# The attention stage of a conditioned transformer block on one core: a new order of the pair step on all five engines

## The chip, the core and the metric

The program runs on one core of a Trainium2 chip. A core has five engines that run side by side, each through its own list of instructions, and that wait for one another by semaphores: TensorE (PE in the rows; its weight loads are PEld) multiplies matrices, VectorE (DVE), ScalarE (ACT) and GpSimd (POOL) work elementwise, and SyncE (SP) starts transfers. 16 DMA engines move data between the chip's memory (HBM) and the core's SBUF; PE writes its results to PSUM. The metric is the device time of one execution in microseconds, lower is better.

## The reference, cut to what matters

Two blocks run over x of shape (32, 128, 512), all in float32: 32 sequences of 128 tokens with 512 features. The first block is a masked two-branch MLP and a feed-forward MLP, both modulated and gated by a condition. The second is attention and a feed-forward MLP. The change is in the attention part of the second block:

```python
xn = _layernorm(x, ln1_w, ln1_b)
xn = _modulate(xn, shift_a, scale_a)               # per sequence
q = (xn @ wq + bq).reshape(B, S, H, hd)...         # H = 16 heads of hd = 32
k = (xn @ wk + bk)...
v = (xn @ wv + bv)...
scores = jnp.einsum('bhqd,bhkd->bhqk', q, k) / math.sqrt(hd)
attn = jax.nn.softmax(scores, axis=-1)
out = jnp.einsum('bhqk,bhkd->bhqd', attn, v)...
x = residual + (out @ wo + bo)
```

## The kernel before, in words

The program has three phases: an MLP phase (two MLPs), `attention_phase`, and an MLP phase (the last feed-forward). The diff touches only `attention_phase`. Nothing is computed by a planner: the order of each engine's instructions is the order in which its `pair_step(n)` is written.

Attention works on pairs: one pair is two sequences of 128 tokens (its tiles 0 and 1), 16 pairs in all. `pair_step(n)` is one step of a software pipeline in which each engine works on three pairs at once: it does the keys, queries, scores, values and the softmax of tile 0 for pair n; the softmax of tile 1, the weighting of the values and the output projection for pair n-1 (the projection of its tile 1 one step later, as pair n-2); and it normalises, turns, modulates and splits the input of pair n+1. Steps -2 to 17 run; steps 2 to 13 are one loop in the program, the others are written out.

To keep float32 accuracy, each operand of a product is split in a high and a low part, and three products are summed. The high part is written by ACT (`kq_high`, `x_high`, `out_high`, `piece_high`), then the low part by DVE (`kq_low`, `x_low`, `out_low`) or POOL (`piece_low`). Names that matter below:

- PE: `keys_queries(n, u)` (L1276, 12 products of 256 columns, u = 0 to 7, three banks of PSUM in turn), `turn(n+1, tile)` (L1322, transposes the normalised input), `project` and `values` (L1276, 12 products of 512 columns each), `scores` (L1306), `weigh` (L1336). The first of a step, `keys_queries(n, 0)`, waits for both `x_low` of its pair. `turn(n+1, tile)` waits for `normalise(n+1, tile)`. `scores(n, 0)` waits for both `modulate(n+1, tile)`, which put the turned input back to SBUF.
- DVE: `stats` (L1520 to L1525) and `normalise` (L1529) of the next input, `row_max` (L1550), `invert` (L1556), `divide` (L1564, tile 0), `turn_probs` (L1571), `x_low` (L1536), `finish` (L1582, adds the projection to the residual).
- ACT: `exponentials` (L1451, four heads a call, two calls for each half e of the 16 heads), `modulate` (L1416), `x_high` (L1429), `copy_values` (L1436), `out_high` (L1441), `piece_high` (L1458).
- POOL: `negative_max` (L1224), `rstd_of` (L1210), `divide` (L1231, tile 1), `add_bias` (L1218, two SBUF inputs of 512 columns), `piece_low` (L1237, the same size; one 1/16 of half of the next phase's weights in each step), `load_x` and `load_piece` (transfers).
- SP: the probabilities go through HBM to be turned: `store_probs`, then `load_probs`; `load_residual` fetches the input again, `store` writes the result.

The `weigh` of a tile needs its probabilities back, `exponentials(n, tile, e)` needs the store of the half e that was there before.

## Time and profile before

| | us |
|---|---|
| runs shown: median (lowest, highest) | 2005.13 (1999.21, 2006.12) |
| the profiled execution, its own time | 2006.12 |
| its span in the profile | 2004.3 |
| PE busy | 1923.0 (96%) |
| PEld, DVE, ACT, POOL busy | 1591.1, 1204.2, 714.9, 487.5 |
| attention, its first product to the first of the next phase | 774.1 to 1288.2 |

The page's chain of work that ended last lies mostly on the products of the last phase. It does not say what holds attention; the timelines of a period do. A row of a timeline gives start, length, engine, line, what is written and read, the count, and in brackets how long the engine sat idle before and what released it. Rows of the page give for each group the busy time, the mean length and the idle time before it. Of the whole program's 2004.3 us, the profile's time lies 1.8 us under the execution's own time.

### The profile page before, as it was taken

What the parts mean: (1) busy time and instruction counts of PE and PEld (TensorE: products, weight loads), DVE (VectorE), ACT (ScalarE), POOL (GpSimd) and SP (SyncE); (2) the same over time, 40 slices, a digit from 0 to 9 for tenths busy, and PEclk for the clock granted to TensorE, in tenths of its full rate; (3) what the DMA queues carried; (4) which work ended last, traced back from release to release, by engine and by line L of the source; (5) the groups of instructions that cost most, each with busy time, mean ns of one, the idle gap of its engine ahead of it and who ended that gap; (6) DMA issues with size and microseconds to landing.
All of it is one profiled execution on the core that took longest, in us unless ns stands there. A gap on an engine that the chain in (4) does not pass through costs nothing. (4 is left out here: it accounts for less than half of the span.)

```text
span 2004.3 us, 33328 instructions
## 1 busy us (share of the span) xinstructions
PE 1923.0 (96%) x11346; PEld 1591.1 (79%) x11346; DVE 1204.2 (60%) x2028; ACT 714.9 (36%) x2104; POOL 487.5 (24%) x572
## 2 busy tenths in 40 slices
PE   6899999999999998999999999699999999999999
PEld 4678888887878887888888888578888888888887
DVE  6567777767777664777877877464352525345322
ACT  3222233332222332667767777331221212122111
POOL 4223333322222220334434434210010101011100
PEclk9999999999999998999999999799999999999999
DMA  8455444444454441566666666631020201102000
GB/s 294 149 160 175 160 157 150 154 139 143 156 167 163 155 134 50 174 199 210 196 207 204 199 203 205 206 101 59 26 79 6 84 26 58 52 31 75 8 22 21
DMA packets 202320, 258.57 MB, mean 129 GB/s; under 512 B 14124, under 2 KB 126344, under 8 KB 202248
## 3 DMA queue, kind: packets, MB, share of 16 engines
q1 hardware_dynamic: 188008, 214.59, 32.2%
q0 software_dynamic: 12080, 38.87, 7.1%
q10 hardware_dynamic: 2160, 4.20, 0.6%
q8 instruction: 38, 0.62, 0.1%
q14 instruction: 34, 0.28, 0.0%
HBM read 166.38 MB, written 91.23 MB: 129 GB/s over the span
## 5 line engine op out<-in xcount | busy, mean ns | idle before, releaser
L617 PE MATMUL mlp_y<-weights,mlp_h 128*128 128x512 f32 x1536 | 380.3, 398 | 14.0 <-DVE mlp_h L854 11.7
L617 PE MATMUL ffn_y<-weights,ffn_h 128*128 128x512 f32 x1536 | 377.6, 395 | 4.0 <-DVE ffn_h L854 4.0
L594 PE MATMUL mlp_m<-xn,weights 128*128 128x512 f32 x1536 | 371.9, 393 | 5.6 <-DVE xn L842 5.6
L594 PE MATMUL ffn_m<-xn,weights 128*128 128x512 f32 x1536 | 369.2, 390 | 2.3 <-PEq L145 2.3
L617 PEld LDWEIGHTS mlp_y<-weights,mlp_h 128*128 128x128 f32 x1536 | 289.3, 189 | 86.3 <-issue 9.2
L617 PEld LDWEIGHTS ffn_y<-weights,ffn_h 128*128 128x128 f32 x1536 | 288.1, 188 | 74.0 <-DVE ffn_h L854 5.7
L594 PEld LDWEIGHTS mlp_m<-xn,weights 128*128 128x128 f32 x1536 | 290.7, 190 | 69.9 <-DVE xn L842 6.0
L594 PEld LDWEIGHTS ffn_m<-xn,weights 128*128 128x128 f32 x1536 | 288.3, 188 | 65.0 <-issue 3.0
L730 ACT ACTIVATE ffn_g<-ffn_m,vecs 128x512 f32<-128x512 f32 x128 | 88.0, 688 | 545.5 <-PE ffn_m L594 540.4
L852 DVE CAST ffn_h<-ffn_g 128x512 fp32r<-128x512 f32 x128 | 57.6, 450 | 373.6 <-ACT ffn_g L730 372.8
L730 ACT ACTIVATE mlp_g<-mlp_m,vecs 128x512 f32<-128x512 f32 x128 | 87.9, 686 | 379.6 <-PE mlp_m L594 372.0
L1276 PE MATMUL att_banks<-xn,weights 128*128 128x256 f32 x1536 | 190.1, 286 | 16.0 <-DVE xn L1536 9.7
L1276 PEld LDWEIGHTS att_banks<-xn,weights 128*128 128x128 f32 x1536 | 186.8, 193 | 18.6 <-DVE xn L1536 11.8
L1276 PE MATMUL att_banks<-weights,xn 128*128 128x512 f32 x780 | 194.8, 407 | 3.1 <-DVE xn L1576 3.1
L1451 ACT ACTIVATE att_probs<-att_s,att_negmax 128x128 f32<-128x128 f32 x512 | 180.3, 381 | 8.5 <-POOL att_negmax L1224 5.7
L1276 PEld LDWEIGHTS att_banks<-weights,xn 128*128 128x128 f32 x780 | 149.9, 196 | 37.9 <-issue 6.7
L722 ACT ACTIVATE mlp_xmod<-mlp_xmod,mod_tables 128x128 f32<-128x128 f32 x248 | 102.4, 483 | 141.5 <-DMA mlp_xmod<-turned_squares 141.3
L471 POOL TENSOR_TENSOR ffn_rstd<-ffn_var_eps,neg_half 128x1 f32<-128x1 f32 x28 | 16.9, 604 | 506.2 <-issue 406.6
L1451 ACT ACTIVATION_READ_ACCUMULATOR att_probs<-att_s,att_negmax 128x1 f32 x512 | 113.9, 223 | 0.0
L486 POOL TENSOR_TENSOR x_tiles<-x_tiles,mlp_bias 128x512 f32<-128x512 f32 x64 | 91.8, 1435 | 63.5 <-DMA mlp_bias<-gate_bias_rows 60.7
L854 DVE TENSOR_TENSOR mlp_h<-mlp_g,mlp_h 128x512 fp32r<-128x512 f32 x128 | 99.1, 774 | 4.4
L852 DVE CAST mlp_h<-mlp_g 128x512 fp32r<-128x512 f32 x128 | 61.1, 477 | 60.9 <-ACT mlp_g L730 60.3
(126 smaller groups left out, 1984.9 us busy)
## 6 DMA issues: line engine op xcount, KB each, us to landing
turned_probs<-att_probs SPq DMA_DIRECT2D x64, 512.0 KB, 3.7
x_tiles<-x SPq DMA_DIRECT2D x98, 256.0 KB, 3.5
x<-x_tiles SPq DMA_DIRECT2D x96, 256.0 KB, 3.5
mlp_bias<-gate_bias_rows POOLq DMA_DIRECT2D x64, 256.0 KB, 4.1
probsT_room<-turned_probs SPq DMA_DIRECT2D x64, 256.0 KB, 4.2
x_tiles<-turned_probs SPq DMA_DIRECT2D x64, 256.0 KB, 3.8
turned_squares<-mlp_xhat SPq DMA_DIRECT2D x62, 256.0 KB, 3.1
mlp_xmod<-turned_squares SPq DMA_DIRECT2D x62, 256.0 KB, 2.9
```

The source lines that it names most:

```text
L471: nc.gpsimd.tensor_tensor(rstd[:, tile:tile + 1], var_eps[:, tile:tile + 1], sh.neg_half[:, 0:1], ALU.pow).then_inc(rstd_done, 1)
L486: nc.gpsimd.tensor_tensor(xt, xt, bias[:, :], ALU.add).then_inc(bias_added, 1)
L594: last = nc.tensor.matmul(m1_ps[:, c % 2, :], st.tiles[0](a, k, c), xn[:, parity, b, k, :], start=s == 0, stop=s == len(steps) - 1)
L617: last = nc.tensor.matmul(y_ps[:, tile, :], h[:, c % 2, a, tile * P:(tile + 1) * P], st.tiles[1](b, c), start=c == 0 and s == 0, stop=c == ...
L722: last = nc.scalar.activation(target, source, ACT.Identity, bias=sh.tables[:, st.table, 1, k, bass.ds(row, 1)], scale=sh.tables[:, st.tabl ...
L730: nc.scalar.activation(g[:, :], m1_ps[:, c % 2, :], st.func, bias=st.bias1(c)).then_inc(act_done, 1)
L852: nc.vector.tensor_copy(h[:, c % 2, HI, :], g[:, :]).then_inc(hhi_done, 1)
L854: nc.vector.tensor_tensor(h[:, c % 2, LO, :], g[:, :], f32(h[:, c % 2, HI, :]), ALU.subtract).then_inc(h_ready, 1)
L1276: last = nc.tensor.matmul(out, lhs, rhs, start=s == 0, stop=s == len(steps) - 1)
L1451: last = nc.scalar.activation(probs[:, e, :, at, :], s_ps[:, head, :].rearrange("p (i c) -> p c i", c=NSQ), ACT.Exp, bias=negmax[:, head:h ...
```

## The change

The instructions stay the same in number and kind but for one wait; their order in `pair_step` is changed on all five engines.

- POOL: `piece_low` moves from the end of the step to behind the second `divide`, and works a step earlier (pair n instead of n-1); `load_piece` likewise. The first `rstd_of` moves ahead of the first `divide`. Both `add_bias` of a pair now stand together at the end of the step; before, the one of tile 1 came a step later, behind the second `divide`.
- ACT: `piece_high` moves to the start of the step. `x_high(n+1, 1)` moves behind the last `exponentials` and `copy_values(n, 0)`. `out_high(n-1, 1)` moves from the next step's start to this step's end, and the second `copy_values` loses its own wait for `out_done`, since the `out_high` ahead of it waits for the same. Keys, queries, exponentials and `modulate` are interleaved anew.
- DVE: `row_max(n-1, 1, 1)` comes one `kq_low` earlier, `normalise` and `stats` of the two tiles are spread over the `kq_low`, `turn_probs(n, 0, 0)` moves ahead of `x_low(n+1, 0)`, and `out_low(n-1, 1)` moves to the end of the step.
- PE: `turn(n+1, 0)` stands ahead of `keys_queries(n, 7)`.
- SP: stores and loads of the probabilities come ahead of the stores of results, the two `load_residual` behind the last `load_probs`.

What DVE has in a row in the middle of one turn of the loop, before (L1529 is `normalise`, L1543 `kq_low`, L1556 `invert`, L1571 `turn_probs`):

```order
L1520 BN_STATS att_bn<-x_tiles 128x6
L1521 REGISTER_ALU
L1523 BN_AGGR att_mv<-att_bn 128x2
L1525 TENSOR_SCALAR att_var_eps<-att_mv 128x1
L1529 TENSOR_SCALAR x_tiles<-x_tiles,att_mv,att_rstd 128x512
L1555 REGISTER_ALU
L1556 RECIPROCAL att_inv<-att_rowsum 128x8
L1529 TENSOR_SCALAR x_tiles<-x_tiles,att_mv,att_rstd 128x512
L1542 REGISTER_ALU
L1543 SCALAR_TENSOR_TENSOR xn<-att_banks,vecs,xn 128x256
L1571 STREAM_TRANSPOSE att_probs<-att_probs 128x1024
```

And of the change (L1534 is now `normalise`, L1548 `kq_low`, L1561 `invert`, L1576 `turn_probs`):

```order
L1534 TENSOR_SCALAR x_tiles<-x_tiles,att_mv,att_rstd 128x512
L1525 BN_STATS att_bn<-x_tiles 128x6
L1526 REGISTER_ALU
L1528 BN_AGGR att_mv<-att_bn 128x2
L1530 TENSOR_SCALAR att_var_eps<-att_mv 128x1
L1547 REGISTER_ALU
L1548 SCALAR_TENSOR_TENSOR xn<-att_banks,vecs,xn 128x256
L1560 REGISTER_ALU
L1561 RECIPROCAL att_inv<-att_rowsum 128x8
L1547 REGISTER_ALU
L1548 SCALAR_TENSOR_TENSOR xn<-att_banks,vecs,xn 128x256
L1534 TENSOR_SCALAR x_tiles<-x_tiles,att_mv,att_rstd 128x512
```

The second `normalise` stood right behind the second `invert`; now a `kq_low` stands between them.

What POOL has in one turn before, from the first `negative_max` of a pair (L1224 is `negative_max`, L1218 `add_bias`, L1237 `piece_low`, L1231 `divide`, L1210 `rstd_of`):

```order
L1224 TENSOR_SCALAR att_negmax<-att_smax 128x8 x2
L1218 TENSOR_TENSOR x_tiles<-x_tiles,att_bo 128x512
L1203 DMA x_tiles<-x 128x512
L1237 TENSOR_TENSOR weights<-att_stage,weights 128x512
L1224 TENSOR_SCALAR att_negmax<-att_smax 128x8
L1203 DMA x_tiles<-x 128x512
L1224 TENSOR_SCALAR att_negmax<-att_smax 128x8
L1231 TENSOR_TENSOR att_probs<-att_probs,att_inv 128x8x4x32
L1210 TENSOR_TENSOR att_rstd<-att_var_eps,neg_half 128x1 x2
L1231 TENSOR_TENSOR att_probs<-att_probs,att_inv 128x8x4x32
L1218 TENSOR_TENSOR x_tiles<-x_tiles,att_bo 128x512
```

And of the change (L1226 `negative_max`, L1220 `add_bias`, L1239 `piece_low`, L1233 `divide`, L1212 `rstd_of`):

```order
L1226 TENSOR_SCALAR att_negmax<-att_smax 128x8
L1205 DMA x_tiles<-x 128x512
L1220 TENSOR_TENSOR x_tiles<-x_tiles,att_bo 128x512 x2
L1226 TENSOR_SCALAR att_negmax<-att_smax 128x8
L1205 DMA x_tiles<-x 128x512
L1226 TENSOR_SCALAR att_negmax<-att_smax 128x8
L1212 TENSOR_TENSOR att_rstd<-att_var_eps,neg_half 128x1
L1233 TENSOR_TENSOR att_probs<-att_probs,att_inv 128x8x4x32
L1212 TENSOR_TENSOR att_rstd<-att_var_eps,neg_half 128x1
L1233 TENSOR_TENSOR att_probs<-att_probs,att_inv 128x8x4x32
L1239 TENSOR_TENSOR weights<-att_stage,weights 128x512
```

Behind the `load_x` of the next tile 0, where one `piece_low` stood, two `add_bias` of the same size now stand in a row.

The diff:

```diff
--- before.py
+++ after.py
@@ -1168,20 +1168,22 @@
                 sp.dma_start(bo_bc[:, :], bo.rearrange("(a n) -> a n", a=1).to_broadcast([P, D])).then_inc(const_loaded, 16)
 
             def pair_step(n):
+                if is_pair(n - 1):
+                    store_probs(n - 1, 0, 1)
+                    load_probs(n - 1, 0, 0)
                 if is_pair(n - 2):
                     store(n - 2, 0)
-                    load_residual(n - 2, 1)
-                if is_pair(n - 1):
-                    store_probs(n - 1, 0, 1)
-                    load_probs(n - 1, 0, 0)
+                if is_pair(n - 1):
                     load_probs(n - 1, 0, 1)
-                    load_residual(n - 1, 0)
                     store_probs(n - 1, 1, 0)
                     store_probs(n - 1, 1, 1)
-                    load_probs(n - 1, 1, 0)
-                    load_probs(n - 1, 1, 1)
                 if is_pair(n - 2):
                     store(n - 2, 1)
+                if is_pair(n - 1):
+                    load_probs(n - 1, 1, 0)
+                    load_residual(n - 1, 0)
+                    load_probs(n - 1, 1, 1)
+                    load_residual(n - 1, 1)
                 if is_pair(n):
                     store_probs(n, 0, 0)
 
@@ -1249,25 +1251,26 @@
                     load_x(n + 1, 1)
                 if is_pair(n - 1):
                     negative_max(n - 1, 1, 1)
+                if is_turned(n + 1):
+                    rstd_of(n + 1, 0)
+                if is_pair(n - 1):
                     divide(n - 1, 0)
                 if is_turned(n + 1):
-                    rstd_of(n + 1, 0)
                     rstd_of(n + 1, 1)
                 if is_pair(n - 1):
                     divide(n - 1, 1)
-                if is_pair(n - 2):
-                    add_bias(n - 2, 1)
-                if is_pair(n - 1):
-                    load_piece(n - 1)
-                if is_pair(n):
+                if is_pair(n):
+                    piece_low(n)
                     negative_max(n, 0, 0)
+                if is_pair(n + 1):
+                    load_piece(n + 1)
+                if is_pair(n):
                     negative_max(n, 0, 1)
-                if is_pair(n - 1):
-                    add_bias(n - 1, 0)
                 if is_turned(n + 2):
                     load_x(n + 2, 0)
                 if is_pair(n - 1):
-                    piece_low(n - 1)
+                    add_bias(n - 1, 0)
+                    add_bias(n - 1, 1)
 
         @block.tensor
         def _(pe):
@@ -1367,9 +1370,11 @@
                     keys_queries(n, 4)
                     keys_queries(n, 5)
                     keys_queries(n, 6)
+                if is_turned(n + 1):
+                    turn(n + 1, 0)
+                if is_pair(n):
                     keys_queries(n, 7)
                 if is_turned(n + 1):
-                    turn(n + 1, 0)
                     turn(n + 1, 1)
                 if is_pair(n - 2):
                     project(n - 2, 1)
@@ -1431,8 +1436,6 @@
             def copy_values(n, tile):
 
                 act.wait_ge(v_done, TPP * n + tile + 1)
-                if not is_first(n):
-                    act.wait_ge(out_done, TPP * (n - 1) + tile + 1)
                 nc.scalar.activation(v[:, tile, :], value_bank(tile), ACT.Copy).then_inc(v_ready, 1)
 
             def out_high(n, tile):
@@ -1464,9 +1467,8 @@
 
             def pair_step(n):
                 if is_pair(n):
+                    piece_high(n)
                     kq_high(n, 0)
-                if is_pair(n - 2):
-                    out_high(n - 2, 1)
                 if is_pair(n - 1):
                     exponentials(n - 1, 1, 0, FIRST_HEADS)
                 if is_pair(n):
@@ -1476,18 +1478,20 @@
                     exponentials(n - 1, 1, 0, LAST_HEADS)
                 if is_pair(n):
                     kq_high(n, 3)
+                if is_pair(n - 1):
+                    exponentials(n - 1, 1, 1, FIRST_HEADS)
+                if is_pair(n):
                     kq_high(n, 4)
                 if is_pair(n - 1):
-                    exponentials(n - 1, 1, 1, FIRST_HEADS)
+                    exponentials(n - 1, 1, 1, LAST_HEADS)
                 if is_pair(n):
                     kq_high(n, 5)
-                if is_pair(n - 1):
-                    exponentials(n - 1, 1, 1, LAST_HEADS)
-                if is_pair(n):
                     kq_high(n, 6)
+                if is_turned(n + 1):
+                    modulate(n + 1, 0)
+                if is_pair(n):
                     kq_high(n, 7)
                 if is_turned(n + 1):
-                    modulate(n + 1, 0)
                     modulate(n + 1, 1)
                 if is_pair(n - 1):
                     out_high(n - 1, 0)
@@ -1497,12 +1501,13 @@
                     exponentials(n, 0, 1, FIRST_HEADS)
                 if is_turned(n + 1):
                     x_high(n + 1, 0)
-                    x_high(n + 1, 1)
                 if is_pair(n):
                     exponentials(n, 0, 1, LAST_HEADS)
                     copy_values(n, 0)
-                if is_pair(n - 1):
-                    piece_high(n - 1)
+                if is_turned(n + 1):
+                    x_high(n + 1, 1)
+                if is_pair(n - 1):
+                    out_high(n - 1, 1)
                 if is_pair(n):
                     copy_values(n, 1)
 
@@ -1600,30 +1605,29 @@
                     turn_probs(n - 1, 0, 1)
                 if is_pair(n):
                     kq_low(n, 0)
+                if is_pair(n - 1):
+                    row_max(n - 1, 1, 1)
+                if is_pair(n):
+                    kq_low(n, 1)
                 if is_turned(n + 1):
                     stats(n + 1, 0)
                 if is_pair(n):
-                    kq_low(n, 1)
-                if is_pair(n - 1):
-                    row_max(n - 1, 1, 1)
-                if is_pair(n):
                     kq_low(n, 2)
                 if is_pair(n - 1):
                     invert(n - 1, 1, 0)
-                if is_pair(n - 2):
-                    out_low(n - 2, 1)
                 if is_pair(n):
                     kq_low(n, 3)
+                if is_turned(n + 1):
+                    normalise(n + 1, 0)
+                    stats(n + 1, 1)
+                if is_pair(n):
                     kq_low(n, 4)
-                if is_turned(n + 1):
-                    stats(n + 1, 1)
-                    normalise(n + 1, 0)
                 if is_pair(n - 1):
                     invert(n - 1, 1, 1)
+                if is_pair(n):
+                    kq_low(n, 5)
                 if is_turned(n + 1):
                     normalise(n + 1, 1)
-                if is_pair(n):
-                    kq_low(n, 5)
                 if is_pair(n - 1):
                     turn_probs(n - 1, 1, 0)
                 if is_pair(n):
@@ -1635,15 +1639,15 @@
                     finish(n - 2, 1)
                 if is_pair(n):
                     row_max(n, 0, 0)
+                if is_pair(n - 1):
+                    out_low(n - 1, 0)
+                if is_pair(n):
                     row_max(n, 0, 1)
-                if is_pair(n - 1):
-                    out_low(n - 1, 0)
-                if is_pair(n):
                     divide(n, 0)
+                    turn_probs(n, 0, 0)
                 if is_turned(n + 1):
                     x_low(n + 1, 0)
                 if is_pair(n):
-                    turn_probs(n, 0, 0)
                     divide(n, 1)
                 if is_turned(n + 1):
                     x_low(n + 1, 1)
@@ -1651,6 +1655,8 @@
                     finish(n - 1, 0)
                 if is_first(n):
                     add_value_bias()
+                if is_pair(n - 1):
+                    out_low(n - 1, 1)
 
             schedule(dve, first, pair_step)
```

## Rows read from the trace of the kernel before

**Rows 1.** window of attention: stretch, us, busy PE PEld DVE ACT POOL, clock, DMA.

```profile
774.00:1254.00 480.00, 462.48 (x4904) 412.08 (x4904) 363.48 (x565) 336.13 (x1358) 180.09 (x216) 0.98 0.60 191
```

**Rows 2.** waits of TensorE inside attention, 830 to 1240 us (total, times, longest).

```profile
PE att_banks L1276 <- DVE xn L1536: 9.2, 14, 0.7
PE att_s L1306 <- ACT x_tiles L1416: 2.4, 12, 0.2
```

**Rows 3.** timeline of PE, one period (start, length, line, names, count, idle).

```profile
985.37 1.56 PE L1306 MATMUL att_s<-xn 32*128 32x128 f32 x48
987.59 11.78 PE L1276 MATMUL att_banks<-xn,weights 128*128 128x256 f32 x96 [0.66 <-DVE xn L1536]
999.21 1.03 PE L1322 MATMUL att_s<-ident,x_tiles 128*128 128x128 f32 x8
1000.00 2.99 PE L1276 MATMUL att_banks<-weights,xn 128*128 128x512 f32 x12
1003.19 1.56 PE L1306 MATMUL att_s<-xn 32*128 32x128 f32 x48 [0.20 <-ACT x_tiles L1416]
```

**Rows 4.** timeline of DVE at the end of that period.

```profile
982.47 0.69 DVE L1536 TENSOR_TENSOR xn<-x_tiles,xn 128x512 fp32r<-128x512 f32 x1 [1.40 <-ACT xn L1429]
984.38 0.20 DVE L1556 RECIPROCAL att_inv<-att_rowsum 128x8 f32<-128x8 f32 x1
984.62 1.23 DVE L1564 TENSOR_TENSOR att_probs<-att_probs,att_inv 128x1024 f32<-128x1024 f32 x1
985.76 1.77 DVE L1536 TENSOR_TENSOR xn<-x_tiles,xn 128x512 fp32r<-128x512 f32 x1
```

**Rows 5.** timeline of POOL at the same place.

```profile
983.46 0.58 POOL L1203 DMA_DIRECT2D x_tiles<-x  x1 [4.42 <-DVE xn L1536]
985.45 1.54 POOL L1237 TENSOR_TENSOR weights<-att_stage,weights 128x512 fp32r<-128x512 f32 x1 [1.40 <-ACT weights L1458]
```

**Rows 6.** timeline of ACT at the same place.

```profile
981.81 1.16 ACT L1429 ACTIVATE xn<-x_tiles 128x512 fp32r<-128x512 f32 x2 [0.83 <-PE att_banks L1276]
982.87 0.35 ACT L1451 ACTIVATE att_probs<-att_s,att_negmax 128x128 f32<-128x128 f32 x1
```

**Rows 7.** line view of `add_bias`: lengths min/median/max in ns.

```profile
L1218 POOL TENSOR_TENSOR x_tiles<-x_tiles,att_bo x32: 1272/1291/1297, 826.4 to 1281.2; 128x512 f32<-128x512 f32 x32
```

**Rows 8.** timelines of DVE and POOL in the last stage.

```profile
1307.64 1.72 DVE L827 TENSOR_SCALAR ffn_xhat<-x_tiles,ffn_mv,ffn_rstd 128x512 f32<-128x512 f32 x1 [0.66 <-POOL ffn_rstd L471]
...
1307.58 1.28 POOL L480 TENSOR_TENSOR x_tiles<-x_tiles,ffn_bias 128x512 f32<-128x512 f32 x1
```

**Rows 9.** timelines of DVE and POOL in the first half of a period.

```profile
998.75 0.20 DVE L1556 RECIPROCAL att_inv<-att_rowsum 128x8 f32<-128x8 f32 x1 [1.10 <-ACT att_probs L1451]
998.87 0.50 DVE L1529 TENSOR_SCALAR x_tiles<-x_tiles,att_mv,att_rstd 128x512 f32<-128x512 f32 x1
...
994.40 1.90 POOL L1231 TENSOR_TENSOR att_probs<-att_probs,att_inv 128x1024 f32<-128x1024 f32 x1 [0.34 <-DVE att_inv L1556]
999.03 2.09 POOL L1231 TENSOR_TENSOR att_probs<-att_probs,att_inv 128x1024 f32<-128x1024 f32 x1 [0.98 <-DVE att_inv L1556]
```

**Rows 10.** the page, DMA issues: count, KB each, median us to landing.

```profile
turned_probs<-att_probs SPq DMA_DIRECT2D x64, 512.0 KB, 3.7
```

**Rows 11.** timelines of SP and ACT: the stored probabilities and who waits.

```profile
990.51 0.32 SPq L1141 DMA_DIRECT2D turned_probs<-att_probs  x1
994.87 0.91 SPq L1153 DMA_DIRECT2D x_tiles<-turned_probs  x2
...
995.46 0.36 ACT L1451 ACTIVATE att_probs<-att_s,att_negmax 128x128 f32<-128x128 f32 x1
```

**Rows 12.** timeline of PE, then windows: the first pair and the drain.

```profile
791.07 2.33 PE L1306 MATMUL att_s<-xn 32*128 32x128 f32 x48 [2.64 <-ACT x_tiles L1416]
...
791.00:802.00 11.00, 10.93 (x75) 9.12 (x76) 3.79 (x4) 5.93 (x26) 0.41 (x2) 0.69 0.01 1
1270.00:1278.00 8.00, 4.78 (x55) 3.37 (x57) 3.27 (x5) 2.15 (x4) 1.44 (x1) 1.00 0.74 233
```

10 lines of the change are left out of this document (5 added, 5 removed).

## The prediction

> **What bounds the kernel now.** The window of attention comes first [rows 1]: PE is busy 462.5 of 480 us there, so about 17 us of idle time is all that a new order can win inside, and the rest of the program is not touched. Then the waits of PE [rows 2]: two kinds repeat in every pair, 0.66 us for the second `x_low` (9.2 us in 14 times) and 0.20 for `modulate` (2.4 in 12). Then one period of PE's timeline [rows 3]. Call S the first `keys_queries` product, 987.59. From S: the 96 products end and the turns start at +11.62 (so 1.45 for each of the eight), the turns take 0.79, `project` starts at +12.41, `scores` of tile 0 at +15.60. The period of 29.7 closes with `scores` of tile 1, 2.22 before the next S (985.37). PE waits on engines that have idle time themselves, so what counts is when each delivers.
>
> Why `x_low` is late stands in DVE's rows: the first takes 0.69, the second 1.77 [rows 4]. POOL's `piece_low` starts at 985.45 and takes 1.54 [rows 5], where an operation of its size takes 1.29 [rows 7]. Read together: POOL stood from 985.45 to 985.70 behind `divide` of DVE (which ends by the record at 985.85, so it lets go 0.15 before its end), ran to 986.99, and `x_low` could begin its 0.69 at 986.84 (again 0.15 before), ending at 987.53. Operations of DVE and POOL that both read SBUF this way exclude each other, and the one that already waits goes next. That is not limited to two inputs: in the last stage L827, a subtract-and-multiply of 128x512 like `normalise`, took 1.72 where a POOL addition began 0.06 us ahead of it; the addition ended at 1308.86, L827 at 1309.36, 0.65 after POOL let go [rows 8].
>
> The page "SBUF — State Buffer" of the Trainium skill, section "Who interferes with whom", has this as a rule: the shared port pair is taken for a whole instruction, and issue order decides who blocks. By that rule, too, moving `piece_low` helps only if nothing of POOL takes its place. Rows 4, 5 and 8 agree with it.
>
> **The end of a period.** The change takes `piece_low` (1.54) away from there. Alone, that would free `x_low` at once: 1.08 us earlier, and PE's 0.66 would go (with `scores` itself ending about 0.5 before S). But behind `load_x` two `add_bias` of 1.29 now stand. `load_residual` is issued behind the first `load_probs`, some 6 us ahead, so they don't wait for data. When do they start? Count from the first `x_high`, t = 981.81 [rows 6]. POOL's `load_x` starts at t+1.65 and takes 0.58 [rows 5]; with 0.03 to the next instruction, `add_bias` starts at t+2.26. DVE's second `divide` needs the last exponentials: before, these start behind both `x_high` (982.87, t+1.06), and `invert` follows 1.51 after, `divide` 0.24 after that [rows 4, 6]; now only one `x_high` of 0.53 stands ahead, so `divide` is ready at t+0.53+1.51+0.24 = t+2.28. That is a race over 0.02 us, and the rows of other pairs repeat within 0.01.
> - POOL first: `add_bias` 984.07 to 985.36, `divide` from 985.21 to 986.44, the second `add_bias` (already waiting) 986.29 to 987.58, `x_low` 987.43 to 988.12, next S at 988.18 where it was 987.59: +0.59 a pair.
> - DVE first: `divide` 984.09 to 985.32, `add_bias` 985.17 to 986.46, `x_low` 986.31 to 987.00, S at 987.06: -0.53.
>
> I take POOL first, since it is ready first by the rows. The second `x_high`, now behind `copy_values`, is done by about 984.8, and the last `copy_values` by 986.6; neither decides.
>
> **The middle of a period.** Before, the second `normalise` stood right behind the second `invert`: 998.75 and 998.87, ahead of POOL's `divide` at 999.03, which lost 0.19 to it (2.09 against 1.90) [rows 9]. Now a `kq_low` stands between. POOL's `divide` starts 0.28 after `invert` starts. `kq_low` waits for `kq_high`, which ACT does behind the exponentials that `invert` waits for, so `normalise` is ready about 0.75 after `invert`: always after POOL. It is then held until 0.15 before `divide`'s end. `invert` itself: those exponentials wait for the store of the half before. The store is issued at S+2.92 and was through before the load at S+7.28 [rows 11]; its median to landing is 3.7 [rows 10]. Now one `out_low` (about 0.6) stands ahead on DVE, so it is issued at S+3.52 and lands between S+7.2 and S+7.9. From the start of these exponentials (S+7.87 before) [rows 11] to `invert` (998.75, S+11.16) it is 3.29, so `invert` is at S+10.5 to S+11.2, POOL's `divide` at 0.28 more, `normalise` from 1.75 after that, 0.50 long, its end S+13.0 to S+13.7. PE wants to turn tile 1 at S+12.0 (seven and one `keys_queries`, 11.62, and half the turns, 0.4). So it stalls 1.0 to 1.7, and `scores` follow the turn by 0.4 and `project` by 2.8: S+16.3 to S+16.9 against S+15.60. Of the stall, 0.39 is paid by the wait for `modulate`, which goes. Net +0.7 to +1.35 a pair; I take +0.95.
>
> The first `normalise` meets POOL's first `divide` in the same way, but PE turns tile 0 only at S+10.2 and it ends near S+9.2: hidden by `keys_queries`, with 1 us to spare.
>
> **Edges.** The first pair: PE stands 2.64 us for the two `modulate` [rows 12]; the first of them now lies beside `keys_queries(n, 7)`, about -0.8 (from 0 to -1.4). In the second pair both effects of that kind cancel to +0.2. In the drain the `out_low` on DVE puts the last exponentials 0.6 later. Clock: behind that idle 2.64 the granted clock was 0.69 in the mean over 11 us, a stretch at the 1.2 GHz level between stretches at 2.4, which is 0.31 x 11 = 3.4 us lost; a window of 8 us in the drain, with PE busy 4.78, stayed at 1.00 [rows 12]. The new idle of 1.8 is nearer to the stands there, so I take -3.4 for the clock, with 0 as the other end.
>
> **Hidden or nothing:** the removed wait of `copy_values` (its `out_high` waits instead), the new places of `piece_high` and `load_piece` (ACT stands idle 3 us at S; the piece is fetched a step ahead), `row_max` one place earlier, SP's new order. `load_probs` of the second half gets one residual load of 256 KB ahead, under 1 us, where its `weigh` comes 8 us later. `piece_low` behind `divide` now runs beside `turn_probs` and `kq_low`, which in this trace were not lengthened by a POOL operation.
>
> **Sum.** 14 pairs by 0.95 = 13.3; 15 ends by 0.59 = 8.9; edges -0.8 + 0.2 + 0.6 - 3.4 = -3.4. Together +18.8 on the profiled execution's 2006.1 (span 2004.3 and 1.8 around it). That execution lies 1.0 above the median of 2005.1, so the forecast is 2023.9, **2024** us.
>
> **Rivals.**
> - *DVE wins the race at the end* (for: 0.02 us is less than I can trust, and a wait may cost POOL a little; against: the rows). Then 13.3 - 8.0 - 3.4 = +2, 2007 us, from 2000 to 2014. 25%.
> - *Neither queue forms: the faster side.* Place: the second `normalise`. If `invert` and `kq_low` come late enough together, or `normalise` is not held by POOL at all, turns are on time and `scores` start at S+15.3: -0.3 a pair, -4.3 in all. With DVE first as well, -4.3 - 8.0 - 3.4 = -15.7, 1990 us. It decides at 0.28 us, the lead of POOL's `divide`; against it stands L827's 1.72. The two together 14%.
> - *`normalise` is free but POOL wins the race:* -4.3 + 8.9 - 3.4 = +1, 2006 us. 8%.
> - *The clock falls in each pair*, since PE now stands twice, 1.25 and 1 to 1.7. 3.4 us each as in the first pair, by 14, on top: near 2070 us. Against it, stands of 0.66 and 1.5 were seen at a clock of 1.00. 6%.
>
> **Numbers.** The forecast case has 47%, alone from 2014 to 2034. The range [1996, 2036] leaves out the faster case and the clock, 20%. Under 0.5% (10 us) a measurement of this kernel can't be told from no change, its three runs lying 7 us apart. Slower than that: 47% + 6% + 4% of the others = 57%. Within it: 27%. Faster: 14% and 2% from the first rival = 16%.
>
> **What would show it.** In a middle pair: `x_low` of tile 1 at about 1.8 us or more and the idle before `keys_queries` 1.2 (POOL first) or none (DVE first); DVE's `divide` at 2.3 instead of 1.23 (POOL first); the second `normalise` at 1.7 to 2.2 instead of 0.50, and a wait of PE at the turns for it of 1 us or more; the wait for `modulate` gone. The period would read 31.2 instead of 29.7. I am wrong if the second `normalise` stays at 0.5, or if `x_low` is 0.69.

## The result and the profile after

| | before | after |
|---|---|---|
| median, us (lowest to highest, runs) | 2003.57 (1999.21 to 2006.12, 4) | 2033.73 (2031.88 to 2036.63, 4) |
| the profiled execution, its own time | 2006.12 | 2031.38 |
| its span | 2004.3 | 2029.6 |
| attention, first product to the first of the next phase | 514.1 | 542.4 |

The ratio is 1.0152, 95% interval [1.014, 1.0166]: the change makes the kernel slower by 30 us. The forecast was 2024 in [1996, 2036], so the direction came out as said, and so did both queues of VectorE behind GpSimd, but one step at the end of a period failed and the size was 10 us short. The rest of the program differs by -3.0 us between the two profiled executions, in a phase that the change doesn't touch; everything else lies in attention.

The window of attention after the change, with the columns of [rows 1]; below it the first `keys_queries` of two pairs, one with the clock at full and one without, and one microsecond of the latter:

```profile
774.00:1254.00 480.00, 446.58 (x4640) 395.50 (x4640) 403.79 (x540) 321.45 (x1293) 164.69 (x208) 0.97 0.55 181
896.12:906.50 10.38, 10.38 (x86) 10.38 (x87) 10.01 (x18) 7.69 (x37) 3.41 (x5) 1.00 0.60 185
927.57:939.40 11.83, 11.83 (x86) 11.83 (x87) 10.26 (x18) 8.06 (x38) 3.58 (x6) 0.86 0.57 177
928.60:929.60 1.00, 1.00 (x6) 1.00 (x6) 1.00 (x2) 0.00 (x0) 0.00 (x0) 0.50 0.00 0
```

PE is busy 446.6 us of 480 where it was 462.5, and DVE's busy time grew from 363 to 404 although fewer of its operations fall into the window (540 for 565): the 40 us are time in which an operation of DVE had begun by its record and stood still. The waits of PE in the same window (total, times, longest) answer to [rows 2]:

```profile
PE att_banks L1279 <- DVE xn L1541: 19.8, 14, 1.4
PE att_s L1325 <- DVE x_tiles L1534: 9.5, 14, 0.7
PE att_s L1309 <- ACT x_tiles L1421: 1.7, 1, 1.7
```

The wait for `x_low` (L1541) is 1.41 a pair instead of 0.66, a new one of 0.68 for `normalise` (L1534) stands at the second turn, and the 0.20 for `modulate` is gone from the middle pairs. One period of PE's timeline, S = 896.12, against [rows 3]:

```profile
893.15 1.56 PE L1309 MATMUL att_s<-xn 32*128 32x128 f32 x48
896.12 10.33 PE L1279 MATMUL att_banks<-xn,weights 128*128 128x256 f32 x84 [1.41 <-DVE xn L1541]
906.29 0.60 PE L1325 MATMUL att_s<-ident,x_tiles 128*128 128x128 f32 x4
...
909.34 0.66 PE L1325 MATMUL att_s<-ident,x_tiles 128*128 128x128 f32 x4 [0.67 <-DVE x_tiles L1534]
...
912.70 1.56 PE L1309 MATMUL att_s<-xn 32*128 32x128 f32 x48
```

`scores` of tile 0 start at S+16.58 (before: S+15.60), and from the last `scores` to the next S it is 2.97 (before: 2.22). The period is 31.4 instead of 29.7. DVE's timeline at the end of the period before S and in its middle, against [rows 4, 9]:

```profile
891.89 3.58 DVE L1569 TENSOR_TENSOR att_probs<-att_probs,att_inv 128x1024 f32<-128x1024 f32 x1
895.39 0.68 DVE L1541 TENSOR_TENSOR xn<-x_tiles,xn 128x512 fp32r<-128x512 f32 x1
...
907.06 0.48 DVE L1548 SCALAR_TENSOR_TENSOR xn<-att_banks,vecs,xn 128x256 fp32r<-128x256 f32 x1
907.46 1.83 DVE L1534 TENSOR_SCALAR x_tiles<-x_tiles,att_mv,att_rstd 128x512 f32<-128x512 f32 x1
```

And POOL's at the same two places, against [rows 5, 9]:

```profile
891.24 0.59 POOL L1205 DMA_DIRECT2D x_tiles<-x  x1 [4.61 <-DVE xn L1541]
891.86 2.52 POOL L1220 TENSOR_TENSOR x_tiles<-x_tiles,att_bo 128x512 f32<-128x512 f32 x2
...
907.11 1.90 POOL L1233 TENSOR_TENSOR att_probs<-att_probs,att_inv 128x1024 f32<-128x1024 f32 x1
908.96 1.46 POOL L1239 TENSOR_TENSOR weights<-att_stage,weights 128x512 fp32r<-128x512 f32 x1
```

The middle is as forecast: `divide` of POOL at 907.11 is ahead of the second `normalise` by 0.35, and `normalise` reads 1.83 where its work is 0.50. It got in between `divide` and `piece_low` (it ends at 909.29, where `divide` ends at 909.01), and `piece_low`, which follows without a pause, reads 1.46 where an operation of its size takes 1.29. The end is not as forecast: POOL was first by 0.03 us, but DVE's `divide` reads 3.58, not 2.3. It began when both `add_bias` were through (894.38 less 0.15, plus its 1.23, is 895.46), and `x_low` behind it was not held at all, 0.68.

### The profile page after: what moved, and what is told of

It is laid out like the page before. It is cut to its first block and busy times, and to the rows that moved or that the text cites. A ratio compares the mean times of both kernels' runs of the same rounds, so it can differ in the third digit from the quotient of the medians.

```text
span 2029.6 us, 33285 instructions
## 1 busy us (share of the span) xinstructions
PE 1933.4 (95%) x11346; PEld 1597.9 (79%) x11346; DVE 1268.1 (62%) x2028; ACT 715.7 (35%) x2104; POOL 477.7 (24%) x572
## 3 DMA queue, kind: packets, MB, share of 16 engines
q1 hardware_dynamic: 188008, 214.59, 31.4%
## 5 line engine op out<-in xcount | busy, mean ns | idle before, releaser
L1279 PE MATMUL att_banks<-xn,weights 128*128 128x256 f32 x1536 | 199.9, 292 | 27.0 <-DVE xn L1541 19.8
L1279 PEld LDWEIGHTS att_banks<-xn,weights 128*128 128x128 f32 x1536 | 193.4, 198 | 32.1 <-DVE xn L1541 22.0
```

Of the source, the lines that this page charges most:

```text
L1279: last = nc.tensor.matmul(out, lhs, rhs, start=s == 0, stop=s == len(steps) - 1)
```

## The experiments

Each time stands beside runs of the kernel before on the same chip (medians 2001.7 to 2003.8). Gains and losses are differences from those runs, beside which the change stands at +30. Twelve kernels ran. "Gap" is the time from the start of the last `scores` to the next S, 2.22 before and 2.97 after; without any wait it is 1.49 (e2).

**e1: the second `normalise` ahead of POOL's `divide`.** On DVE, with the first `normalise` behind the `stats` of tile 1 as well:

```diff
                 if is_turned(n + 1):
-                    normalise(n + 1, 0)
                     stats(n + 1, 1)
+                    normalise(n + 1, 0)
...
                 if is_pair(n - 1):
                     invert(n - 1, 1, 1)
-                if is_pair(n):
-                    kq_low(n, 5)
                 if is_turned(n + 1):
                     normalise(n + 1, 1)
+                if is_pair(n):
+                    kq_low(n, 5)
```

> The changed kernel with only DVE's middle altered: stats of tile 1 ahead of the first normalise, and the second normalise right behind the second invert, ahead of kq_low 5. Theory (the lock): normalise then starts about 0.15 us ahead of POOL's second divide and takes 0.5 instead of 1.83; the wait of PE at the turn of tile 1 (0.68) goes, scores start at S+15.2 to 15.4 instead of S+16.56, the period falls from 31.42 to about 30.1, 14 pairs by 1.3 = 18 us less than the changed kernel (2033.7), so about 2015. Rival (the turn is late because too much work stands ahead of normalise on DVE, whoever holds the ports): the same work stands ahead, so the turn stays 0.7 late and the time stays near 2033. The end of the period (2.97 from the last scores to the next S) stays in both.

Measured: 2015.5 us, ratio 1.0061 [1.0044, 1.0078]. DVE and POOL in the middle of a pair:

```profile
1025.18 0.49 DVE L1534 TENSOR_SCALAR x_tiles<-x_tiles,att_mv,att_rstd 128x512 f32<-128x512 f32 x1
...
1025.34 2.09 POOL L1233 TENSOR_TENSOR att_probs<-att_probs,att_inv 128x1024 f32<-128x1024 f32 x1 [1.05 <-DVE att_inv L1561]
```

The order of DVE in the middle was the cause (two things moved, the `stats` and the `kq_low`, and no run takes them apart): `normalise` is ahead of POOL by 0.16 and reads 0.49 again, POOL's `divide` pays 0.19 (2.09), the wait at the turns is gone, `scores` start at S+15.33, the period is 30.2. The term of the middle is worth 18 us of the 30.

**e2: both `add_bias` behind DVE's `divide`.** On POOL:

```diff
                 if is_pair(n - 1):
+                    if is_pair(n):
+                        pool.wait_ge(dve_divided, 2 * n + 2)
                     add_bias(n - 1, 0)
                     add_bias(n - 1, 1)
```

> The changed kernel with one more wait on POOL: add_bias starts only when DVE's second divide is done. Theory (POOL wins the race by 0.03 us and its two add_bias hold divide): divide takes 1.23 instead of 3.58, x_low of tile 1 follows it back to back and ends 2.3 us earlier, PE starts the next pair 1.55 to 1.7 after the last scores instead of 2.97: 1.3 less in each of 15 ends, about 2014 us. Rival (add_bias only shifts: it now waits behind divide, is first in line and holds x_low in its stead, as piece_low did in the kernel before): x_low takes 1.9, the gap stays near 2.2, about 2022 us. Second rival (finish then waits for add_bias and delays row_max and all behind it): the gap closes but the turn or the scores come later by as much, about 2033.

Measured: 2011.0 us, ratio 1.0042 [1.0026, 1.0059]. DVE and POOL at the end of a pair:

```profile
1009.65 1.23 DVE L1571 TENSOR_TENSOR att_probs<-att_probs,att_inv 128x1024 f32<-128x1024 f32 x1
1010.79 0.69 DVE L1543 TENSOR_TENSOR xn<-x_tiles,xn 128x512 fp32r<-128x512 f32 x1
1012.72 0.69 DVE L1589 TENSOR_TENSOR x_tiles<-att_banks,x_tiles 128x512 f32<-128x512 f32 x1 [1.25 <-POOL x_tiles L1220]
...
1010.96 2.90 POOL L1220 TENSOR_TENSOR x_tiles<-x_tiles,att_bo 128x512 f32<-128x512 f32 x2 [1.37 <-DVE att_probs L1571]
```

`divide` 1.23, `x_low` 0.69, no wait of PE at S: gap 1.49. `finish` waits 1.25 for its late bias. The end of the period is worth 23 us, more than its own 0.75 x 14, because with the gap at 1.49 S no longer waits at all; and no pair shows a lowered clock. A part is given back: the period is 30.40, where 31.42 less the 1.48 of the gap would be 29.94; PE now waits 0.34 a pair for a `kq_low` of DVE (4.8 us in 14 times between 830 and 1240 us).

**e3: e1 and e2 together.**

> Both edits of the two runs before it. Theory: the gains add, since one lies in the middle and one at the end of a period: period 28.8, 2033.7 - 18 - 19 = 1997 us, and the four stretches at the lower clock of the changed kernel (1.5 us each) go as PE no longer stands, so 1990 to 1997, faster than the kernel before (2003.6). Rival (one hides the other, or the clock does not depend on the idle time): 2003 to 2015.

Measured: 1988.5 us, ratio 0.9928 [0.9911, 0.9945], period 28.91; from 830 to 1240 us the waits view shows no wait of PE at all. With both queues taken away, the changed kernel beats the one before by 15 us.

**e4: a transfer's issue between the two additions.** On POOL:

```diff
-                if is_pair(n + 1):
-                    load_piece(n + 1)
...
                 if is_pair(n - 1):
                     add_bias(n - 1, 0)
+                if is_pair(n + 1):
+                    load_piece(n + 1)
+                if is_pair(n - 1):
                     add_bias(n - 1, 1)
```

> The changed kernel with load_piece (a transfer issued by POOL, about 0.6 us) between the two add_bias. Theory of the prediction (an operation that waits goes next as soon as the other engine has a gap): divide gets its turn behind the first add_bias and takes 2.3 to 2.4 instead of 3.58, then the second add_bias holds x_low instead (1.8 to 2.0); the gap from the last scores to the next S falls only from 2.97 to 2.8, within 3 us of the changed kernel in all. Rival (POOL keeps the ports until its list of additions is through, whatever lies between): divide stays at 3.6 or gets longer.

Measured: 2047.4 us (two runs), ratio 1.0219 [1.0198, 1.0239]. DVE, then POOL:

```profile
994.76 4.17 DVE L1570 TENSOR_TENSOR att_probs<-att_probs,att_inv 128x1024 f32<-128x1024 f32 x1
...
994.76 1.30 POOL L1220 TENSOR_TENSOR x_tiles<-x_tiles,att_bo 128x512 f32<-128x512 f32 x1
995.98 0.56 POOL L1245 DMA_DIRECT2D att_stage<-in_L_cond_w_dram  x1
996.56 1.28 POOL L1220 TENSOR_TENSOR x_tiles<-x_tiles,att_bo 128x512 f32<-128x512 f32 x1
```

My theory fell: for 0.6 us POOL only issued a transfer, and `divide` did not get in; it waited for all three, 4.17. This is the rival's case, and it is 14 us slower still.

**e5: `divide` arrives later.** `turn_probs(n, 0, 0)` behind the first `x_low` again, so that the tie of 0.03 us becomes a clear lead of POOL.

```diff
                     divide(n, 0)
-                    turn_probs(n, 0, 0)
                 if is_turned(n + 1):
                     x_low(n + 1, 0)
                 if is_pair(n):
+                    turn_probs(n, 0, 0)
                     divide(n, 1)
```

> The changed kernel with one DVE operation moved back: turn_probs of the first half stands behind the first x_low again, so that DVE's second divide arrives about 0.6 us behind the start of POOL's first add_bias instead of 0.03 (turn_probs, 1.25 us, now ends near t+0.6 where t is the addition's start). It asks what a DVE operation waits for that meets two POOL additions in a row. Theory A, POOL keeps the ports as long as its next operation can start at once: divide begins only at the end of the second addition, so its record reads about 3.0 instead of 3.58, it ends where it did, x_low stays 0.68, and the gap between the last scores and the next keys_queries stays near 2.97; total 2034 within 3. Rival B, it was the tie of 0.03 us (both ask at the same moment, and POOL's second operation was already there): with 0.6 us of lead divide waits for one addition only, its record reads 1.8, x_low is then held by the second addition (about 1.8 us), and the gap is some 0.2 shorter or equal. The record of divide, 3.0 against 1.8, tells them apart; the total hardly does.

Measured: 2035.4 us, ratio 1.0152 [1.0136, 1.0167]. DVE, then POOL:

```profile
1025.02 3.27 DVE L1569 TENSOR_TENSOR att_probs<-att_probs,att_inv 128x1024 f32<-128x1024 f32 x1
...
1024.67 2.53 POOL L1220 TENSOR_TENSOR x_tiles<-x_tiles,att_bo 128x512 f32<-128x512 f32 x2
```

The lead was 0.35, not 0.6, but the reading is clear: with one addition `divide` would read 2.0; it reads 3.27 and ends with 1.23 behind the second (1027.20 less 0.15, plus 1.23, is 1028.28). Theory A; the tie was not the reason.

**e6: the piece alone.** The kernel before, with `piece_high`, `piece_low` and `load_piece` where the change has them and all else as it was.

```diff
+                    piece_low(n)
                     negative_max(n, 0, 0)
+                if is_pair(n + 1):
+                    load_piece(n + 1)
...
                     load_x(n + 2, 0)
-                if is_pair(n - 1):
-                    piece_low(n - 1)
```

> The kernel before with one part of the change alone: piece_high at the head of ACT's step, piece_low right behind POOL's second divide and load_piece of the next pair behind the first negative_max, as in the changed kernel; everything else as before. Theory: the 1.54 us of piece_low that held the second x_low (1.77) is away from the end of the period and nothing takes its place, x_low reads 0.69, the 0.66 us that PE waits for it goes, and the period is about 29.1 instead of 29.72: 15 periods by 0.55 to 0.7 are 8 to 10 us, so 1993 to 1996. Rival: piece_low in its new place (about S+15.3) holds DVE's or delays POOL's negative_max and so the exponentials behind the first scores, or piece_high delays kq_high: then another wait appears and the time is within 4 us of before, 1999 to 2007.

Measured: 1992.9 us, ratio 0.9941 [0.9928, 0.9955]. PE from the last `scores` of one pair to the first of the next:

```profile
980.94 1.56 PE L1306 MATMUL att_s<-xn 32*128 32x128 f32 x48
982.43 11.78 PE L1276 MATMUL att_banks<-xn,weights 128*128 128x256 f32 x96
...
997.97 1.56 PE L1306 MATMUL att_s<-xn 32*128 32x128 f32 x48
```

Gap 1.49, period 28.94, and the wait for `modulate` doesn't appear any more. The piece's path alone gains 10.9 us, by the mechanism that the prediction gave for it; nothing takes its place.

**e7: additions ahead of `load_x`.** e1, and on POOL:

```diff
+                if is_pair(n - 1):
+                    add_bias(n - 1, 0)
+                    add_bias(n - 1, 1)
                 if is_turned(n + 2):
                     load_x(n + 2, 0)
-                if is_pair(n - 1):
-                    add_bias(n - 1, 0)
-                    add_bias(n - 1, 1)
```

> The changed kernel with normalise placed as in e1, and POOL's two add_bias ahead of load_x(n+2, 0) instead of behind it. They need no wait on DVE then: they start right behind negative_max, some 1.0 us ahead of DVE's first divide, and are over long before the second. Theory A (POOL keeps the ports over both additions): the first divide of 1.22 us reads about 2.6, its turn_probs and the first x_low move 1.3 later, but DVE stood idle 0.70 and PE has 1.5 us of cover, so the second x_low still arrives in time: period 28.9 to 29.1, 1987 to 1992 in all. Rival B (one addition at a time, the waiting one goes next): the first divide reads about 1.4 and the second addition 2.4; then the exponentials' stores are earlier, same total. Rival C: the 1.3 us is not covered, PE waits at keys_queries again, 2000 or more.

Measured: 1992.0 us, ratio 0.9937 [0.9921, 0.9952]. The time came as expected, the way there did not. DVE, then POOL:

```profile
1003.50 1.22 DVE L1569 TENSOR_TENSOR att_probs<-att_probs,att_inv 128x1024 f32<-128x1024 f32 x1
1004.65 1.77 DVE L1541 TENSOR_TENSOR xn<-x_tiles,xn 128x512 fp32r<-128x512 f32 x1
...
1001.31 1.29 POOL L1220 TENSOR_TENSOR x_tiles<-x_tiles,att_bo 128x512 f32<-128x512 f32 x1 [3.05 <-DMA x_tiles<-x]
1003.66 2.21 POOL L1220 TENSOR_TENSOR x_tiles<-x_tiles,att_bo 128x512 f32<-128x512 f32 x1 [1.06 <-DMA x_tiles<-x]
```

The residual tiles arrive only at 1001.31 and 1003.66, so the additions stand apart and this run can't say what a first `divide` would wait for. Here POOL came second (held by `divide` until 1004.57), and then DVE's `x_low` got in right after that one addition, ahead of POOL's `load_x`.

**e8: POOL's waits for the data ahead of both additions.**

```diff
                 xt = residual[:, tile, :]
-                pool.wait_ge(residual_loaded[tile], 16 * (n + 1))
...
                 if is_pair(n - 1):
+                    pool.wait_ge(residual_loaded[0], 16 * n)
+                    pool.wait_ge(residual_loaded[1], 16 * n)
                     add_bias(n - 1, 0)
                     add_bias(n - 1, 1)
```

> The changed kernel with POOL's two waits for the residual tiles (long fulfilled) both ahead of the first add_bias, so that nothing at all stands between the two additions, as between those of the last stage, where DVE's operations got in after every single addition. Rival B (the wait between the additions is what let POOL ask again first): DVE's divide now waits for one addition only and reads 2.3, x_low about 1.8, as the prediction had it. Theory A (the waits are no part of it): divide stays at 3.6 and x_low at 0.68. The total moves by less than 5 us either way.

Measured in one run: 2015.6 us. DVE, then POOL, in a middle pair, and then `divide` and the additions of a later one:

```profile
1013.25 1.23 DVE L1570 TENSOR_TENSOR att_probs<-att_probs,att_inv 128x1024 f32<-128x1024 f32 x1
1014.39 1.78 DVE L1542 TENSOR_TENSOR xn<-x_tiles,xn 128x512 fp32r<-128x512 f32 x1
...
1012.61 0.60 POOL L1205 DMA_DIRECT2D x_tiles<-x  x1 [4.61 <-DVE xn L1542]
1013.33 3.99 POOL L1219 TENSOR_TENSOR x_tiles<-x_tiles,att_bo 128x512 f32<-128x512 f32 x2
...
1225.65 2.37 DVE L1570 TENSOR_TENSOR att_probs<-att_probs,att_inv 128x1024 f32<-128x1024 f32 x1
...
1225.62 3.52 POOL L1219 TENSOR_TENSOR x_tiles<-x_tiles,att_bo 128x512 f32<-128x512 f32 x2
```

The waits were not long fulfilled, against what I had written: the second residual tile lands late. In 12 of the 15 pairs the first addition starts 0.11 to 1.35 us behind `load_x` (0.12 in the pair shown), and in ten of them the trace names that transfer; in the other three, with the same two waits, it starts 0.03 behind as after the change. So in 12 pairs DVE's `divide` was first, by 0.08 us in the pair shown, and 17 us came back. This is the recorded rival "DVE wins the race" with its signature: `divide` 1.23, gap 1.71 (-0.51 against 2.22, the forecast said -0.53). `x_low` is held by one addition, and gets in ahead of the second. The three pairs in which POOL was first do put the question that the run was made for, with no wait between the additions, and they answer it both ways: `divide` is held over both in two of them (3.58 and 3.60, at 830.76 and 1073.58) and gets in behind the first in one (2.37, at 1225.65).

**e9: `divide` in two halves.** Whether the waiting operation's size kept it out.

```diff
-                nc.vector.tensor_tensor(half, half, inv[:, heads].unsqueeze(2).unsqueeze(3).to_broadcast([P, HALF, NSQ, SQ]),
-                                        ALU.mult).then_inc(dve_divided, 1)
+                quarter = HALF // 2
+                for at in (0, quarter):
+                    part = half[:, at:at + quarter, :, :]
+                    last = nc.vector.tensor_tensor(part, part, inv[:, HALF * e + at:HALF * e + at + quarter].unsqueeze(2).unsqueeze(3).to_broadcast([P, quarter, NSQ, SQ]),
+                                                   ALU.mult)
+                last.then_inc(dve_divided, 1)
```

> The changed kernel with each DVE divide issued as two operations of four heads (128x512) instead of one of eight (128x1024). It asks whether it was the size or shape of the waiting operation that kept it out: the operations that got in between POOL's additions in the last stage were all 128x512. Rival C (the shape decides): the first half (0.65) is let in behind the first addition and reads about 1.9, the second half is held by the second addition. Theory A (any DVE operation that asks at that moment is out for both additions): the first half reads about 3.0, the second 0.65, x_low 0.68. The total is 2 to 4 us above the changed kernel for the added instructions, less if the halves get in.

Measured in one run: 2034.4 us. The two halves together read 3.67, `x_low` 0.68, the wait of PE at S 1.50. Neither half got in between, in any of 15 pairs; the size of the waiting operation is not what kept it out.

**e10: the second addition waits for the first.**

```diff
                 if n == 0 and tile == 0:
                     pool.wait_ge(bo_ready, 1)
+                if tile:
+                    pool.wait_ge(bias_added, TPP * n + 1)
```

> The changed kernel where the second add_bias waits for the semaphore of the first, so that POOL cannot have it ready when the first ends. Theory A (POOL keeps the ports because its next operation is ready at once): DVE's divide gets in behind the first addition and reads about 2.3 (less the 0.15 to 0.2 by which the start shifts), the second addition reads 2.3 and holds x_low to about 1.8: the gap between scores and keys_queries is 2.8 instead of 2.97, the total 2029 to 2035. Rival D (DVE gets in only once POOL has waited for DVE or stands idle for longer than that, as the 0.5 us of a transfer's issue between the additions didn't let it in): divide stays at 3.6 or more and the gap at 3.0 to 3.2, total 2034 to 2040.

Measured: 2028.0 us, ratio 1.0126 [1.0109, 1.0143]. DVE, then POOL:

```profile
1018.86 2.37 DVE L1571 TENSOR_TENSOR att_probs<-att_probs,att_inv 128x1024 f32<-128x1024 f32 x1
1021.15 1.75 DVE L1543 TENSOR_TENSOR xn<-x_tiles,xn 128x512 fp32r<-128x512 f32 x1
...
1018.84 3.52 POOL L1222 TENSOR_TENSOR x_tiles<-x_tiles,att_bo 128x512 f32<-128x512 f32 x2
```

One wait on POOL's own semaphore lets DVE in behind the first addition: 2.37 and 1.75, gap 2.84, idle before S 1.26. These are the forecast's 2.3, 1.8, +0.59 (measured +0.62) and 1.2. Attention takes 538.0 us where it takes 542.4 after the change: the missed step cost about 4 us, one stretch at the lower clock fewer (1.2) included. In the totals, against the runs before on each chip, it is 4 us too, with intervals that overlap.

**e11: the waits ahead of `load_x`**, to keep POOL's lead and have nothing between the additions.

```diff
                 xt = residual[:, tile, :]
-                pool.wait_ge(residual_loaded[tile], 16 * (n + 1))
...
+                if is_pair(n - 1):
+                    pool.wait_ge(residual_loaded[0], 16 * n)
+                    pool.wait_ge(residual_loaded[1], 16 * n)
                 if is_turned(n + 2):
                     load_x(n + 2, 0)
```

> The changed kernel with POOL's two waits for the residual tiles ahead of load_x(n+2, 0), so that nothing stands between load_x and the first add_bias (which keeps its lead over DVE's divide, unlike in e8) and nothing between the two additions. Rival B (it is the wait between the additions that kept DVE out): divide reads 2.3, x_low 1.8, gap about 2.8 and total about 2028, as in e10. Theory A (POOL keeps the ports over operations that follow one another directly, wait or no wait): divide 3.6, x_low 0.68, gap 2.97, 2031 to 2036. If the race is lost again (divide 1.23), it is 2015 as in e8 and tells nothing on this.

Measured: 2020.3 us, ratio 1.0082 [1.0066, 1.0097], and the four runs are 11 us apart. DVE, then POOL:

```profile
1019.60 1.23 DVE L1571 TENSOR_TENSOR att_probs<-att_probs,att_inv 128x1024 f32<-128x1024 f32 x1
1020.74 3.30 DVE L1543 TENSOR_TENSOR xn<-x_tiles,xn 128x512 fp32r<-128x512 f32 x1
...
1020.36 0.59 POOL L1205 DMA_DIRECT2D x_tiles<-x  x1 [6.01 <-DMA x_tiles<-x]
1020.98 2.50 POOL L1219 TENSOR_TENSOR x_tiles<-x_tiles,att_bo 128x512 f32<-128x512 f32 x2
```

`load_x` now stood behind the residual's arrival (6.01 idle) and came late in some pairs; there `x_low` met the additions instead of `divide`. It was held over both in six pairs (3.12 to 3.56; 3.30 here), though no wait stood between them, and let in behind the first in one where nothing had held that addition (1.83, at 1270.05). With e8, the wait instruction between the additions is not needed to keep DVE out. And `x_low` was ready when `divide` ended, 1020.83, which is 0.15 before the first addition; POOL was then issuing a transfer. In four other pairs of this trace it was ready 0.15 to 0.40 ahead of the addition, and was held over both all the same.

**e12: the piece and the turns.** e6, and on PE (and in the same way `modulate(n+1, 0)` ahead of `kq_high(n, 7)` on ACT):

```diff
                     keys_queries(n, 6)
-                    keys_queries(n, 7)
                 if is_turned(n + 1):
                     turn(n + 1, 0)
+                if is_pair(n):
+                    keys_queries(n, 7)
+                if is_turned(n + 1):
                     turn(n + 1, 1)
```

> e6 (the kernel before with the piece's three steps moved) plus the second useful part of the change: turn(n+1, 0) ahead of keys_queries(n, 7) on PE, and modulate(n+1, 0) ahead of kq_high(n, 7) on ACT. Theory: the middle pairs stay as in e6 (28.97 a pair), the first pair loses its 3.3 us (idle 1.0 and the stretch at the low clock), so 1988 to 1991, 2 to 5 under e6. Rival: DVE's first normalise, which stands where it did before, or kq_high(n, 7) behind modulate makes scores late by some tenths in each pair: then within 1.5 us of e6 or above it.

Measured: 1982.9 us, ratio 0.9914 [0.99, 0.9928], the fastest of all. PE over the same stretch as in e6:

```profile
1000.92 1.56 PE L1306 MATMUL att_s<-xn 32*128 32x128 f32 x48
1002.41 10.33 PE L1276 MATMUL att_banks<-xn,weights 128*128 128x256 f32 x84
...
1017.81 1.56 PE L1306 MATMUL att_s<-xn 32*128 32x128 f32 x48
```

`scores` start at S+15.40 (e6: S+15.54), the period is 28.80 against 28.94, the first two periods 28.98 and 28.14 against 31.98 and 31.82. It was more than I gave it: I had left the second pair out, which gained 3.7. DVE's and POOL's order in the middle are those of the kernel before, so no second queue forms. These two parts gain 19 us, and the rest of the change costs about 50 on top of them (attention 492.3 us here, 542.4 after the change). With both queues taken away (e3) the whole change gains 15; its attention is 5.7 us longer than with these two parts alone, though the intervals of the two ratios overlap.

## Why the prediction was right and where it missed

In attention the change was priced at +18.8 and measured at 542.4 - 514.1 = +28.3, on one execution of each kernel.

| stretch | forecast | measured |
|---|---|---|
| first pair (idle and clock) | -4.2 | 32.22 to 28.91: -3.3 |
| second pair, its end included | +0.8 | 32.55 to 33.28: +0.7 |
| 13 periods, middle | 13 x 0.95 | 13 x 0.96 |
| 13 periods, end | 13 x 0.59 | 13 x 0.75 |
| 13 periods, clock | 0 | 4 x 1.22 = +4.9 |
| last pair and drain | +2.1 | 63.12 to 66.67: +3.6 |

- **The middle of a period: right** in its mechanism and its sum. POOL's `divide` comes first, `normalise` reads 1.7 to 2.0, and `modulate`'s 0.20 has gone. The stall at the second turn was 0.68 and not 1 or more, because PE itself comes there at S+12.54 (the products from 906.97 take 1.69) and not at S+12.0. The sum does not feel it, since it goes by the end of `normalise`, which came at S+13.2 (forecast: 13.0 to 13.7). There "the one that already waits goes next" holds: `normalise` goes ahead of `piece_low`. e1 undoes the stall with DVE's order alone.
- **The end of a period: the race was called right, its price was mis-sized.** POOL was first, by 0.03 for the 0.02 forecast. The step that failed is "the one that already waits goes next", by which `divide` waits for one addition and `x_low` for the other. The prediction said that it is wrong if `x_low` is 0.69: it was 0.68, since `divide` had waited for both (3.58 for 2.3). I had it from [rows 4, 5, 8], where POOL was the one that had been kept waiting, or had one addition only. Here POOL went on to its second addition with DVE waiting, in all 15 pairs: 0.75 instead of 0.59. e10 shows the forecast's numbers once the second addition waits for the first, and an attention 4.4 us shorter. Why POOL goes on here and not in the middle of a period stays open.
- **The race decides 17 us**: in e8 (one run), where it fell to DVE in 12 of 15 pairs, the change costs 13.6 us instead of 30. The rival's +2 was too low for it: the regular periods cost +0.45 each where it had 0.42, but its attention, 11.3 longer, has 5.2 in the last pair and the drain where I had 1.0, 0.7 in the second pair for -0.3, -3.1 in the first for -4.2, and three irregular periods with 3 us between them, two of which end with POOL first. That POOL was first after the change was called on 0.02 us, less than the rows could bear; there the forecast had luck.
- **First pair: its clock term was mis-sized.** The stand of PE fell from 2.64 to 1.69 us, -0.95 for the -0.8 of the sum. But the clock fell behind it all the same, to 0.79, 0.50 and 0.86 in the three stretches of 2 us from 787.08: that is 1.7 us lost, where 3.4 were lost before and the sum had none left. In e12 the clock stayed at 1.00 behind the same stand of 1.69, so either can happen.
- **Clock: the missed term.** I gave "the clock falls in each pair" 6% at 3.4 us each. What happens is between that and nothing: in 4 of the 14 middle pairs the 84 products take 11.82 instead of 10.33, with a granted clock of 0.86 over the stretch and of 0.50, the 1.2 GHz level, in its second to fourth microsecond (0.50 in the window row above), and the period is 1.22 longer. That is 4.9 us of the 9.5 missed in attention; the ends of the 13 periods are 2.1 and the last pair with the drain 1.5.
- **Last pair and drain: +3.6 for +2.1.** The waits for `normalise` grew by 0.82 and 0.75 there (9.95 and 1.80 for 9.13 and 1.05), that for the stored probabilities by 1.04 (2.72 for 1.68). No run takes them apart.
- **Hidden or nothing: held** in the middle pairs, for the removed wait of `copy_values`, the piece's path and SP's order. None of them appears among the waits of PE, and e6 shows the piece's path alone as a pure gain.

## What to carry to other kernels

Where VectorE and GpSimd both work in SBUF, price an operation by what the other engine does at the moment it becomes ready, not by its own length; who was first by 0.03 us decided 17 us of this kernel, and a start of GpSimd's 0.1 us later turned it round. Do not count on VectorE getting in between two GpSimd operations in a row, where its operation is on the critical path: release them behind it (e2), or let the second wait for the first (e10). And take a reordering of several parts apart, since two of these gain 19 us alone.
